# One pool of four PSUM banks in place of a pair for maxima and two single banks for gate and up

## The diff under test

The pairs `a0` and `a1` become one tile `um` of four banks. A static pass over the events gives every user a place in it: two neighbouring banks for `part` and `pair1`, one for each of the others, gate and up included. A bank counts as free once its reader stands earlier in the list; among the free places the one given back longest ago is taken, and a gate/up prefers a bank whose neighbour (number xor 1) is still held. One semaphore, `u_read`, counts VectorE's releases in VectorE's order, in place of `m_read` and `hid_ready`. The matmuls of `keep_clock` into the first gate/up bank, one per step of the first sample's score loop, are left out. The tile `xqT` now lies in `att`.

```diff
-        xqT = sb("xqT", [P, NQ])
+        xqT = att[:, :, :, :].rearrange("p s h d -> p (s h d)")
-        a0, a1 = psum("a0", 1024), psum("a1", 1024)
+        um = psum("um", 2048)
-        m_bank = [a0[:, 0:512], a0[:, 512:1024]]
-        gu_bank = [a1[:, 0:512], a1[:, 512:1024]]
-        quarter = m_bank + gu_bank
+        quarter = [um[:, 512 * k:512 * (k + 1)] for k in range(4)]
...
             if kind in M_NEED:
                 slot[ev] = nslot
-                use = (0, 1) if M_NEED[kind] == 2 else (0,) if bank_used[0] < bank_used[1] else (1,)
-                m_at[ev], m_free[ev] = use[0], max(bank_used[k] for k in use) + 1
-                for k in use:
-                    bank_used[k] = nslot
                 nslot += 1
+            if kind in M_NEED or kind == "hd":
+                rel["gu" if kind == "hd" else kind, b, n] = nrel
+                nrel += 1
...
+        seen, last = 0, [-1] * 4
+        for ev in EV:
+            kind = ev[0]
+            if kind in M_NEED or kind == "gu":
+                need = M_NEED.get(kind, 1)
+                at = [range(k, k + need) for k in range(5 - need) if max(last[k:k + need]) < seen]
+                own = min(at, key=lambda r: (kind == "gu" and last[r[0] ^ 1] < seen, max(last[k] for k in r)))
+                u_free[ev] = max(last[k] for k in own) + 1
+                place[ev] = list(own)
+                for k in own:
+                    last[k] = rel[ev]
+            if kind in M_NEED or kind == "hd":
+                seen += 1
...
             def free_slot(ev):
-                if m_free[ev] > 0:
-                    pe.wait_ge(m_read, m_free[ev])
-                return m_bank[m_at[ev]]
+                if u_free[ev] > 0:
+                    pe.wait_ge(u_read, u_free[ev])
+                return quarter[place[ev][0]]
...
-                if own >= 2:
-                    pe.wait_ge(hid_ready, own - 1)
+                g = free_slot(("gu", b, u))
                 if b == 0 and u == len(chunk0):
                     pe.wait_ge(w3_in, 16 * 15)
-                g = gu_bank[own % 2]
...
                 bank = free_slot(("dn", b, e))
                 pieces = down_pieces(l, own)
-                pe.wait_ge(hid_ready, NCH * b + max(u for u, _, _, _ in pieces) + 1)
+                pe.wait_ge(u_read, rel["gu", b, max(u for u, _, _, _ in pieces)] + 1)
...
                     scores(b, n)
-                    if b == 0 or n < 0:
-                        keep_clock(1, gu_bank[0])
...
-                dve.tensor_reduce(mx[:, p % 2, s, :, j], a0[:, :].rearrange("p (h k) -> p h k", h=2)[:, :, 0:w], AX, ALU.max,
-                                  negate=True).then_inc(m_read, 1)
+                dve.tensor_reduce(mx[:, p % 2, s, :, j], pair[:, :, 0:w], AX, ALU.max,
+                                  negate=True).then_inc(u_read, 1)
...
-                dve.tensor_tensor(hid[0:nr, own % NHID, :], t, g[0:nr, NQ:2 * NQ], ALU.mult).then_inc(hid_ready, 1)
+                dve.tensor_tensor(hid[0:nr, own % NHID, :], t, g[0:nr, NQ:2 * NQ], ALU.mult).then_inc(u_read, 1)
```

More of the change, by code:

```diff
@@ L175, in build @@
         xb_ready, acc_done, out_ready = (sem(n) for n in ("xb_ready", "acc_done", "out_ready"))
-        f_psum, f_read, m_psum, m_read = (sem(n) for n in ("f_psum", "f_read", "m_psum", "m_read"))
+        f_psum, f_read, m_psum, u_read = (sem(n) for n in ("f_psum", "f_read", "m_psum", "u_read"))
         nm_ready, m_ready, pv_done, oT_ready, at_ready = (sem(n) for n in ("nm_ready", "m_ready", "pv_done", "oT_ready", "at_ready"))
@@ L184, in build @@
         lz_ready, le_ready, rt_ready = sem("lz_ready"), sem("le_ready"), sem("rt_ready")
-        gu_ready, th_ready, gt_done, hid_ready = (sem(n) for n in ("gu_ready", "th_ready", "gt_done", "hid_ready"))
+        gu_ready, th_ready, gt_done = (sem(n) for n in ("gu_ready", "th_ready", "gt_done"))
         kf_ready, kp0_ready, kres_ready, kp1_ready, kp_ready = (sem(n) for n in ("kf_ready", "kp0_ready", "kres_ready", "kp1_ready", "kp_ready"))
@@ L341, in build @@
         EV = order()
-        fill, slot, serial = {}, {}, {}
-        m_at, m_free, bank_used = {}, {}, [-1, -1]
-        nfill = nslot = 0
+        fill, slot, rel, place, u_free, serial = {}, {}, {}, {}, {}, {}
+        nfill = nslot = nrel = 0
         for ev in EV:
-            kind = ev[0]
+            kind, b, n = ev
             if kind in F_NEED:
@@ L351, in build @@
                 slot[ev] = nslot
-                use = (0, 1) if M_NEED[kind] == 2 else (0,) if bank_used[0] < bank_used[1] else (1,)
-                m_at[ev], m_free[ev] = use[0], max(bank_used[k] for k in use) + 1
-                for k in use:
-                    bank_used[k] = nslot
                 nslot += 1
+            if kind in M_NEED or kind == "hd":
+                rel["gu" if kind == "hd" else kind, b, n] = nrel
+                nrel += 1
             group = "norm" if kind in ("n4a", "n1a", "n2a", "n3a") else "le" if kind in ("le0", "le1") else kind if kind == "key" else None
             if group:
-                serial[ev] = sum(1 for g in serial.values() if g[0] == group)
-                serial[ev] = (group, serial[ev] + 1)
+                serial[ev] = (group, 1 + sum(1 for g in serial.values() if g[0] == group))
+        seen, last = 0, [-1] * 4
[11 more added lines that the diff above has]
+                seen += 1
         count = {ev: n for ev, (group, n) in serial.items()}
@@ L541, in max_part @@
                 free_slot(("part", b, k))
+                own = [quarter[q] for q in place["part", b, k]]
                 n = min(KM, NK - j * KM)
@@ L544, in max_part @@
                     o = SLOT * hh
-                    m = pe.matmul(m_bank[hh][:, 0:n], qa[o:o + SLOT, p, s, :], kst[o:o + SLOT, p, j * KM:j * KM + n], start=True, stop=True)
+                    m = pe.matmul(own[hh][:, 0:n], qa[o:o + SLOT, p, s, :], kst[o:o + SLOT, p, j * KM:j * KM + n], start=True, stop=True)
                 m.then_inc(m_psum, 1)
@@ L578, in max_pair @@
                 free_slot(("pair1", b, p))
+                own = [quarter[q] for q in place["pair1", b, p]]
                 if p == 0:
                     pe.wait_ge(k1st_in, 16 * 2 * NT * (b + 1))
-                    pe.wait_ge(m_read, slot["mq", b, 0] + 1)
+                    pe.wait_ge(u_read, rel["mq", b, 0] + 1)
                 pe.wait_ge(f_read, fill["all1", b, p // 4] + 1)
                 for hh in range(2):
-                    pe.matmul(m_bank[hh], identb[:, :], maskq[:, :, :].rearrange("p s k -> p (s k)"), start=True, stop=False)
+                    pe.matmul(own[hh], identb[:, :], maskq[:, :, :].rearrange("p s k -> p (s k)"), start=True, stop=False)
                 for s in range(NS):
@@ L587, in max_pair @@
                         o = SLOT * hh
-                        m = pe.matmul(m_bank[hh][:, s * NK1:(s + 1) * NK1], qa1[o:o + SLOT, p, s, :], k1st[o:o + SLOT, p, :],
+                        m = pe.matmul(own[hh][:, s * NK1:(s + 1) * NK1], qa1[o:o + SLOT, p, s, :], k1st[o:o + SLOT, p, :],
                                       start=False, stop=(s == NS - 1))
@@ L619, in gate_up @@
                 n = chunk_rows(u)
-                own = NCH * b + u
                 if l == 0 and u == 0:
-                    pe.wait_ge(m_read, slot["xT1", b, 0] + 1)
+                    pe.wait_ge(u_read, rel["xT1", b, 0] + 1)
                 if u == len(chunk0):
-                    pe.wait_ge(m_read, slot["xT3", b, 0] + 1)
-                if own >= 2:
-                    pe.wait_ge(hid_ready, own - 1)
+                    pe.wait_ge(u_read, rel["xT3", b, 0] + 1)
+                g = free_slot(("gu", b, u))
                 if b == 0 and u == len(chunk0):
                     pe.wait_ge(w3_in, 16 * 15)
-                g = gu_bank[own % 2]
                 wa, wb = ([w[:, e * I0 + j * P:e * I0 + j * P + n] for w in (w1T, w3T)] if l == 0 else [w[:, e, 0:n] for w in (wg_sb, wu_sb)])
@@ L730, in _ @@
                     bank = free_slot(ev)
-                    pe.wait_ge(m_read, slot["xT4", b, 0] + 1)
+                    pe.wait_ge(u_read, rel["xT4", b, 0] + 1)
                     project(bank, xqT, wq_sb[:, :]).then_inc(m_psum, 1)
@@ L745, in _ @@
                     bank = free_slot(ev)
-                    pe.wait_ge(m_read, slot["aT0", b, 0] + 1)
+                    pe.wait_ge(u_read, rel["aT0", b, 0] + 1)
                     project(bank, attT, wo_sb[:, :]).then_inc(m_psum, 1)
@@ L757, in _ @@
                     bank = free_slot(ev)
-                    pe.wait_ge(m_read, slot["xT2", b, 0] + 1)
+                    pe.wait_ge(u_read, rel["xT2", b, 0] + 1)
                     project(bank, xnT[0], wq1T[:, :]).then_inc(m_psum, 1)
@@ L783, in _ @@
                     bank = free_slot(ev)
-                    pe.wait_ge(m_read, slot["aT1", b, 0] + 1)
+                    pe.wait_ge(u_read, rel["aT1", b, 0] + 1)
                     project(bank, attT, wo1T[:, :]).then_inc(m_psum, 1)
@@ L823, in _ @@
```

(60 more changed lines are left out.)

## The program it belongs to

```python
x = x + xattn0(layernorm(x), ctx)            # 16 heads of 8, softmax over 1601 keys
x = x + ffn0(layernorm(x))                   # 9 experts, hidden 352, top 2 by sigmoid
x = x + xattn1(layernorm(x), ctx, indices)   # each token attends to its 64 drawn rows of 256
x = x + ffn1(layernorm(x))                   # 8 experts, hidden 176, top 2, and a shared one

# of an FFN: every expert is computed, and weighted by cw (zero where it wasn't chosen)
h = silu(x @ w1[e].T) * (x @ w3[e].T)
out = out + cw[:, e:e + 1] * (h @ w2[e].T)
```

## Where the time went without the edit

| profiled execution, before | |
|---|---|
| its own time | 2341.89 us |
| span | 2340.1 us |
| TensorE matmul busy | 1817.9 us (78%) |
| TensorE weight load busy | 942.5 us (40%) |
| VectorE busy | 1154.0 us (49%) |
| ScalarE busy | 891.7 us (38%) |
| GpSimd busy | 721.6 us (31%) |
| mean granted TensorE clock | 0.83 of full |
| in the chain that ended last: TensorE / VectorE | 59% / 27% |

### Its profile

The page is one execution under the profiler, slowest core; times in us unless marked ns, Lnnn a source line. Parts: engine busy times, 40 slices in busy tenths (PEclk is TensorE's granted clock), DMA queues, the critical chain, the costliest instruction groups (busy, mean ns, idle before and its releaser), DMA issues.

```text
span 2340.1 us, 35481 instructions
## 1 busy us (share of the span) xinstructions
PE 1817.9 (78%) x12960; PEld 942.5 (40%) x13006; DVE 1154.0 (49%) x2452; ACT 891.7 (38%) x2215; POOL 721.6 (31%) x1201
## 2 busy tenths in 40 slices
PE   3488787778877788778877778777787787778867
PEld 2133352344424444244443445333452344424535
DVE  3355565345653456444663455534556346643533
ACT  2265344523444244432445324452244523353131
POOL 1344134502354023620236113361134501261040
PEclk8599698868987788877988789695898869987986
DMA  6301101000100001000110000000001000000000
GB/s 162 75 29 37 29 21 23 22 11 27 29 20 13 9 30 34 12 21 3 32 30 17 16 20 21 23 22 11 21 21 23 22 11 3 1 1 11 3 1 3
DMA packets 64861, 53.73 MB, mean 23 GB/s; under 512 B 14762, under 2 KB 57140, under 8 KB 64692
## 3 DMA queue, kind: packets, MB, share of 16 engines
q1 hardware_dynamic: 64692, 51.47, 8.8%
HBM read 38.98 MB, written 12.46 MB: 22 GB/s over the span
## 4 chain that ended last, share of the span: by engine, by line
PE 59%; DVE 27%; ACT 4%; issue 4%; POOL 4%; SPq 1%; DMA 1%; ACTq 0%; POOLq 0%; DVEq 0%
DVE mx L1009 15%; PE a L642 12%; PE ob L572 8%; PE a L631 7%; PE a L545 6%; PE a L632 6%; PE b L558 4%; DVE hid L1023 2%; DVE th L1021 2%; PE b L521 2%; PE a L584 2%; PE b L597 2%; ACT big L867 1%; POOL big L1213 1%; PE b L613 1%
## 5 line engine op out<-in xcount | busy, mean ns | idle before, releaser
L1009 DVE TENSOR_REDUCE mx<-a 128x2 f32<-128x802 f32 (+1 forms) x512 | 507.8, 992 | 384.2 <-PE a L545 380.0
L819 ACT ACTIVATE probs<-b 128x512 f32<-128x512 f32 (+1 forms) x896 | 458.6, 563 | 271.0 <-PE b L558 262.6
L825 ACT ACTIVATE th<-a 128x256 f32<-128x256 f32 (+3 forms) x328 | 125.7, 383 | 747.7 <-PE a L632 747.5
L572 PE MATMUL ob<-probs,vaug 128*9 128x256 f32 (+1 forms) x3328 | 324.6, 442 | 0.0
L1177 POOL TENSOR_TENSOR big<-iotab,idx_lo 128x512 bf16<-128x512 bf16 x256 | 264.4, 1044 | 124.9 <-PE b L721 120.5
L545 PE MATMUL a<-kst,qa 64*128 64x401 bf16 (+1 forms) x1024 | 200.5, 388 | 82.7 <-DVE mx L1009 59.1
L1028 DVE SCALAR_TENSOR_TENSOR x<-a,cw,x 128x128 f32<-128x128 f32 x288 | 87.7, 346 | 295.1 <-PE a L642 295.1
L558 PE MATMUL b<-big,kst 64*128 64x256 bf16 (+1 forms) x1664 | 193.3, 309 | 33.7 <-ACT big L867 15.3
L642 PE MATMUL a<-wd_sb,hid 128*128 128x128 f32 (+1 forms) x576 | 155.5, 385 | 59.2 <-DVE mx L1009 39.9
L631 PE MATMUL a<-xnT,w1T 128*128 128x256 f32 (+1 forms) x432 | 150.9, 433 | 49.2 <-DVE hid L1023 49.2
L1140 POOL CAST qst<-nm 128x4 bf16<-128x4 f32 x64 | 14.4, 225 | 524.4 <-DVE nm L1015 524.4
(11 more groups left out here) (202 smaller groups left out, 2370.5 us busy)
## 6 DMA issues: line engine op xcount, KB each, us to landing
kst<-k_parts SPq DMA_DIRECT2D x384, 50.0 KB
k_parts<-big SPq DMA_DIRECT2D x72, 128.0 KB, 1.9
ctx_sb<-in_ctx SPq DMA_DIRECT2D x8, 768.0 KB
k1st<-k_parts SPq DMA_DIRECT2D x96, 32.0 KB
k_parts<-big SPq DMA_DIRECT2D x24, 64.0 KB, 1.6
kst<-in_L_ffn_w SPq DMA_DIRECT2D x1, 1408.0 KB
x<-in_x SPq DMA_DIRECT2D x8, 128.0 KB, 2.2
out<-x SPq DMA_DIRECT2D x8, 128.0 KB, 1.8
```

Source lines behind the costliest of these rows:

```text
L572: m = pe.matmul(ob[q:q + V1, 0:NQ], vaug[b % 2][0:kn, c, 2 * p + hh, :], probs[0:kn, (2 * (NGB * b + g) + hh) % NPS, (c % 2) * NQ:(c % 2 + ...
L819: act.activation(probs[0:kn, (2 * own + hh) % NPS, 0:w], bs[(e + hh) % 3][0:kn, 0:w], ACT.Exp).then_inc(f_read, 1)
L825: act.activation(th[0:nr, own % NTH, :], gu_bank[own % 2][0:nr, 0:NQ], ACT.Tanh, scale=0.5).then_inc(th_ready, 1)
L1009: dve.tensor_reduce(mx[:, p % 2, s, :, j], a0[:, :].rearrange("p (h k) -> p h k", h=2)[:, :, 0:w], AX, ALU.max, negate=True).then_inc(m_re ...
```

## Expected

The prediction took TensorE, mostly waiting for VectorE to give back PSUM banks, to bound the kernel. Minus 55 us (80 less 25 given back), minus 10 and minus 7 summed to minus 72 us, 2270 us, range 2215 to 2332 us.

## Timing with the edit

Faster: a run takes 8.1% less time than it did.

The changed kernel takes 2146.95 us (median of three runs, 2142.28 to 2154.85) against 2341.81 us before. The ratio is 0.919, with a 95% interval of 0.912 to 0.926. A second set of runs gave a ratio of 0.915 (0.909 to 0.920).

A forecast was written before the change was run, and what follows sets the result against it.

The forecast's parts named there:

- What bounds the kernel: Whole kernel: TensorE busy 78% of the span, VectorE 49%; between stretches TensorE mostly waits for VectorE to give back a PSUM bank.
- Maxima and transposes: Score matmuls, second attention's pairs, transposes: with four banks and no gate/up outstanding, 80 us of about 121 us waits go.
- Gate/up's waits for hidden values: Where gate/up are in flight: the 38.1 us that gate/up wait for hidden values stay.
- The list of rows: Waits for the reduction just before, in 1,720 us: score matmuls 35.4, second attention's pairs 32.9, transposes 20.5, down projections 66.2 us.
- Down projections: nearly a draw: At down projections: no wait for a reduction (about 1.1 us), but next gate/up waits for their accumulation; minus 10 us.
- The feared 0.9 us for each of the 144 down projections: At the gate/up after each down projection: a 0.9 us wait, 130 us in all, less 90 us saved at down projections.
- that rival: Next gate/up wait 0.9 us, maxima gain little, first sample loses clock: about 2375 us; chance 0.10 for slower by over 1%.
- 25 us given back: Later waits on ScalarE and on VectorE's order take back 25 us of the 80 us, leaving minus 55 us.
- Shorter waits had no effect on the clock: No term for a higher clock from shorter waits; only a possible small fall in the first sample, inside minus 7 us.
- a term of minus 7 us: First sample: 56 filler matmuls of 390 ns, 22 us, go; part lay in gaps, clock may fall a little: minus 7 us.

## Review

### Why the prediction was right about the direction and wrong about the size

The main cause of the gain: TensorE no longer waits, in its fixed order of work, for the VectorE reduction just before. Waits that a reduction ended fell from 235.5 to 42.1 us, and new waits took the place of part of them: of the 195 us, 128 us are less idle time of TensorE and 67 us less busy time, mostly the same matmuls at a higher clock. With the change kept but every user put back on its old banks, the kernel took 2338 us, as long as before (ratio 0.999, 0.996 to 1.002). Letting only the maxima alternate between pairs gave 127 us, letting only the users of one bank (down projections, transposes, projections) off the maxima's pair gave 70 us, and the whole change 195 us.

The prediction said minus 72 us, 2270 us, with a range of 2215 to 2332; it was 2147. Step by step:

- **What bounds the kernel** was right: TensorE, held up by VectorE's release of banks.
- **Maxima and transposes: two thirds of about 121 us go, 80 us, where no gate/up are in flight.** The waits for a reduction at the score matmuls, the second attention's pairs and the transposes fell from 120.4 us (59.1, 35.7 and 25.6) to 38.0 us (32.9, 4.5 and 0.6), so by 82 us. This term was right, and so was the place: 75.7 of 125.2 us over five samples came in the second attention, where no gate/up are in flight, and in the two FFNs the score matmuls' waits for a reduction hardly moved (16.3 and 16.1 us). Gate/up's waits for hidden values, which were to stay, went from 50.0 to 42.1 us.
- **The list of rows was too short.** Five smaller kinds of wait for a reduction were left out (routing logits 14.2, score matmuls behind the second attention's reduction 12.2, projections 12.1, the mask's transpose 5.7, and pairs behind the second attention's reduction 2.3 us, together 46.5 us before), and 45 us of them went. The forecast put these at nothing without a reason, and this is the first term that failed.
- **Down projections: nearly a draw, minus 10 us.** The mechanism was as described: their wait for a reduction fell from 68.6 to 2.6 us, and gate/up behind them now wait for the accumulation, 45.6 us where waits for an accumulation had been 3.3 us. The balance of these rows is minus 24 us. With the down projections alone kept away from gate/up's neighbour, the kernel took 2164 us against 2147 and 2141, so 17 to 23 us, with intervals that overlap a little; as TensorE's waits added up to the same there (387.5 and 387.7 us), the move was a draw in waits, and what it gave is clock (in the two FFNs over five samples 20.7 of 23.5 us are the same matmuls taking less time). The feared 0.9 us for each of the 144 down projections did not come: 65 waits, none over 0.7 us. That price had no row behind it (0.05 and 0.61 us make 0.66), and the 2375 us of that rival do not follow from its terms either: 130 less 90 us added to 2342 are 2382 us, and how the rest comes to minus 7 is not said.
- **25 us given back to later waits on ScalarE and on VectorE's order** was about right. TensorE's waits by name fell by 126.0 us in all (513.7 to 387.7); the three terms above are 82 + 45 + 24 = 151 us, so 25 us came back: 13 us in waits for ScalarE (68.2 to 81.3), 12 us in waits for the normalised tokens (35.3 to 47.4), and smaller rows both ways.
- **Shorter waits had no effect on the clock in the forecast.** This is the step that failed outright. Its only word on the clock was that it may fall a little in the first sample, where 56 filler matmuls go, a term of minus 7 us in all. There it did fall (0.87 to 0.84 between 100 and 240 us), but over the whole execution it rose from 0.83 to 0.85, and TensorE was busy for 67.2 us less. The filler's 56 matmuls are 22 us of that; the other 45 us are the same matmuls at a higher clock. Over five samples, where no filler ever stood, the same 8,011 matmuls were busy for 1118.4 us before and 1074.4 after, at a granted clock of 0.83 and 0.87, and the time at 1.2 GHz fell from 484.6 to 343.7 us. Leaving the filler out cost or brought nothing that could be measured: with it out, the old bank places, the one semaphore and `xqT` in `att`, the kernel took as long as before.

Put together: 82 + 45 + 24 - 25 = 126 us of waits, and 67 us of busy time, is 193 of the 195 us. The forecast had 72. Of the 123 us between, 60 are busy time (67 where it had 7), 45 are the rows left out, and 14 the down projections. This is a balance of TensorE's time in one pair of profiled executions, and not a measurement of each term by itself.

That what TensorE does in its waits moves the clock, and that waits are not only found together with a low one, was tested: with the old banks and 239 short filler matmuls ahead of the maxima of both attentions during the second one, where TensorE waits about 1 us, half-clock time there fell from 193 us to 122 us, and the kernel took 0.7% less time than before (ratio 0.993, 0.989 to 0.996) although it did more. The fillers add work as well as shorten waits, so that run shows the two together. Seventeen executions of the kernel before give another size, as the time of one and the same kernel went with its clock: the one at a mean clock of 0.836 took 2330.2 us, the one at 0.811 took 2361.1 us, 1,240 us per unit of clock. The step from 0.827 to 0.854 in the profiled pair is worth an estimated 33 us by that, beside 45 us by busy time; how the 195 us divide between waits and clock is known no better than that.

The Trainium skill, TensorE: Matmul & The Clock Gate, section What's actually happening, says that the chip sets TensorE's clock by how busy the engine has been of late; the fillers' run agrees, with 193 us at half clock against 122. The Trainium skill, Perfetto Trace Analysis, section Optimizing Tensor Performance, advises: "Independent matmul groups should rotate through different PSUM banks so the ACT/DVE evacuation of one overlaps the next group's matmuls". The run in which only the maxima rotate agrees, with 127 us.

### What to carry to other kernels

When engines walk a fixed list, a bank that two unlike users share couples them: the reader's last operation holds up whichever user comes next, and all that stands behind it. Before pricing such a change, add up every wait that the same releaser ended, the small rows too, since here they were a fifth of the whole. And where TensorE runs at half clock for a good part of a stretch (a sixth to over a half in this kernel), a microsecond of its waiting that goes can be worth more than a microsecond (here 128 us less idle time came with 45 us less busy time for the same matmuls); leave a term for it.

### What the runs showed of the hardware

In the kernel before, TensorE ran at 1.2 GHz for 193 of the 506 us of the second attention in five samples, although none of its waits was long in the stretch looked at: from 643 to 745 us, at a mean clock of 0.81, the view of waits has 31 of them, 23 us together, the longest 2.1 us. So the clock also falls where all waits are short, and it rose when some of them were filled: to 0.87 in the same stretch of the kernel with fillers.

The effect also reached past the place where it was made. FFN 1 behind the stretch with fillers, in which nothing had been changed, spent 147 us at half clock where it had been 203 (before) and 222 (old places, no fillers), and took 337.0 us against 351.8 and 358.2.
